# Folding the softmax division of a last attention layer into the products that turn its exponentials

## The edit

There are three parts. First, in the last layer VectorE makes the reciprocals of a pair's two columns of sums as soon as both exponentials are there, GpSimd multiplies the identity by them to two 128x128 diagonals, and TensorE turns each block of exponentials by a product with the diagonal, not by a transpose; the widened reciprocals, their turn and copy and the last multiplication are gone, and ScalarE copies the values out. Second, in layers 1 and 2 ScalarE and VectorE split the queries straight from the bank, with the scale moved into the exponential. Third, the first product waits for three smaller transfers, the rest have semaphores of their own, and the products with zeros (at the start and ahead of layer 1's first row) are gone.

```diff
-FIRST_W = (("ident", P), ("mean", P), ("centre", P), ("q0", P), ("k0", P), ("v0", P))
+FIRST_W = (("q0", P), ("k0", P), ("v0", P), ("ident", P), ("mean", P), ("centre", P))
...
-        scale = at(Step("DVE", "q_scale", bias, r, after=[pe], b=b), tick)
-        low = at(Step("ACT", "q_lo", r, after=[scale], b=b), tick)
-        split = at(Step("DVE", "q_split", r, after=[low], b=b), tick)
-        before = [scale]
+        low = at(Step("ACT", "q_lo", bias, r, after=[pe], b=b), tick)
+        split = at(Step("DVE", "q_split", bias, r, after=[low], b=b), tick)
+        before = [split]
...
-        val = at(Step("PE", "values3", i, 1, after=[rec, begin], b=s.b), PROBS3[-1].tick + 4)
-        turn = at(Step("ACT", "recip_turned", i, after=[val] + back, b=s.b), 0)
-        norm3 = at(Step("DVE", "normalise3", i, after=[turn], b=s.b), 0)
+        val = at(Step("PE", "values3", i, 1, after=[begin], b=s.b), PROBS3[-1].tick + 4)
+        out3 = at(Step("ACT", "attention3", i, after=[val], b=s.b), val.tick + 1)
...
-            sp.dma_start(w1_sb[:, :], first_w).then_inc(loaded, 16)
-            sp.dma_start(x[:, :], x_t).then_inc(loaded, 16)
-            sp.dma_start(ctx_sb[:, :], ctx_t).then_inc(loaded, 16)
-            sp.dma_start(col_sb[:, :], cols).then_inc(loaded, 16)
+            sp.dma_start(w1_sb[:, 0:2 * P], first_w[:, 0:2 * P]).then_inc(loaded_q, 16)
+            sp.dma_start(x[:, :], x_t).then_inc(loaded_q, 16)
+            sp.dma_start(col_sb[:, :], cols).then_inc(loaded_q, 16)
+            sp.dma_start(ctx_sb[:, :], ctx_t).then_inc(loaded_ctx, 16)
+            sp.dma_start(w1_sb[:, 2 * P:], first_w[:, 2 * P:]).then_inc(loaded, 16)
...
             def turned_probs(item):
-                pe.wait_ge(exp3_done, n0 + 2)
+                pe.wait_ge(diagonals_made, n0 // 2 + 1)
                 for n in (n0, n0 + 1):
                     for c in range(SK // P):
-                        mm = pe.transpose(ps_t[:, 2 * (item.m % T_SLOTS) + n - n0, c * P:(c + 1) * P],
-                                          probs3[:, n % PROBS_RING, c * P:(c + 1) * P], w("ident"))
+                        mm = pe.matmul(ps_t[:, 2 * (item.m % T_SLOTS) + n - n0, c * P:(c + 1) * P],
+                                       probs3[:, n % PROBS_RING, c * P:(c + 1) * P], diagonals[:, n0 // 2 % 2, n - n0, :],
+                                       start=True, stop=True)
...
-                for qt in range(2 * part):
-                    mm = pe.transpose(o[:, SQ + qt * P:SQ + (qt + 1) * P], recip_wide[:, i % 2, qt, :], w("ident"))
...
-            pe.wait_ge(zeros_made, 1)
-            keep_warm(12, ps_o[:, 0, :])
-            pe.wait_ge(loaded, 16 * N_FIRST)
+            pe.wait_ge(loaded_q, 16 * N_QUERIES)
...
+            def reciprocals(n):
+                k = n // 2
+                dve.wait_ge(exp3_done, n + 2)
+                if k >= 8:
+                    dve.wait_ge(diagonals_made, k - 7)
+                dve.reciprocal(recip3[:, n % 16:n % 16 + 2], row_sum3[:, n % 16:n % 16 + 2]).then_inc(recips_made, 1)
...
+            def diagonal(n):
+                k = n // 2
+                if k >= 2:
+                    pool.wait_ge(turn_full, PROBS3[k - 2].m + 1)
+                pool.wait_ge(recips_made, k + 1)
+                pool.tensor_tensor(diagonals[:, k % 2, :, :], w("ident").unsqueeze(1).to_broadcast([P, 2, P]),
+                                  recip3[:, n % 16:n % 16 + 2].unsqueeze(2).to_broadcast([P, 2, P]),
+                                  ALU.mult).then_inc(diagonals_made, 1)
```

More of the change, by code:

```diff
@@ L38 @@
                   ("bqs", SG), ("scs", SG), ("bks", SG), ("bks_lo", SG), ("bos", 1), ("box", 1), ("bfc", 1),
-                  ("bvs", 2), ("bvx", 2), ("bv3", PAIRS), ("bqx", SG), ("bkx", 1),
+                  ("bvs", 2), ("bvx", 2), ("bv3", PAIRS), ("bqx", SG), ("bqx_lo", SG), ("bkx", 1),
                   ("b12", 2 * CH), ("b3", 1), ("g1", 1), ("e1", 1), ("g2", 1), ("e2", 1), ("g3", 1), ("e3", 1),
@@ L118 @@
 MOVED = [0, 0]
-LONG = ("silu_exp", "silu_log", "silu_recip", "q_lo", "q_split", "q_scale", "ffn_bias", "ffn_gate", "sums", "sum_log",
+LONG = ("silu_exp", "silu_log", "silu_recip", "q_lo", "q_split", "ffn_bias", "ffn_gate", "sums", "sum_log",
         "sum_recip", "silu_product")
@@ L305, in last_layer @@
             PROBS3.append(item)
-        first_at = cur - 1
-        before = [VALUES3[i - 2][1]] if i >= 2 else []
-        rec = at(Step("DVE", "recips", i, after=before, b=s.b), max(first_at + 3, max(PV_AT) + 1))
         begin = at(Step("PE", "values3", i, 0, after=last, b=s.b), PROBS3[-1].tick + 2)
-        val = at(Step("PE", "values3", i, 1, after=[rec, begin], b=s.b), PROBS3[-1].tick + 4)
-        back = [VALUES3[i - 2][2]] if i >= 2 else []
-        turn = at(Step("ACT", "recip_turned", i, after=[val] + back, b=s.b), 0)
-        norm3 = at(Step("DVE", "normalise3", i, after=[turn], b=s.b), 0)
-        norm3.tick = turn.tick = val.tick + 1
-        VALUES3[i] = (rec, val, norm3)
-        last = [norm3]
+        val = at(Step("PE", "values3", i, 1, after=[begin], b=s.b), PROBS3[-1].tick + 4)
+        out3 = at(Step("ACT", "attention3", i, after=[val], b=s.b), val.tick + 1)
+        VALUES3[i] = (begin, val, out3)
+        last = [out3]
         if p == PAIRS - 2:
-            FC0[s.b] = at(Step("PE", "fc", 0, after=[norm3] + last_glue, b=s.b), norm3.tick + 1)
+            FC0[s.b] = at(Step("PE", "fc", 0, after=[out3] + last_glue, b=s.b), out3.tick + 1)
             last_glue[:] = [FC0[s.b]]
-    return cur, norm3
+    return cur, out3
 _cur = 1
@@ L493, in program @@
         neg_mask = sb("neg_mask", [P, B * 2, SK], BF16)
-        dist_b = sb("dist_b", [P, 2, SQ], BF16)
+        (dist_b, biased), (diagonals,) = in_turn(
+            [("dist_b", [P, 2, SQ], BF16), ("biased", [P, 2, SQ], BF16)], [("diagonals", [P, 2, 2, P])])
         ident_b = sb("ident_b", [P, P], BF16)
@@ L509, in program @@
             [("k_high", [P, NC], F32R), ("k_low", [P, NC], F32R)], [("biased3", [P, 2, SK]), ("probs3", [P, PROBS_RING, SK])])
-        (q_tiles,), (q3_0, turned_a, recip_wide, recip_turned, spare, q3_1) = in_turn(
+        (q_tiles,), (q3_0, turned_a, spare, q3_1) = in_turn(
             [("q_tiles", [P, B, 2, SG, 2, SQ], F32R)],
             [("q3_0", [P, PAIRS, SQ]), ("turned_a", [P, TURNED_RING // 2, SK]),
-             ("recip_wide", [P, 2, 2, P]), ("recip_turned", [P, 2, SQ]), ("spare", [P, 2 * SK]), ("q3_1", [P, PAIRS, SQ])])
+             ("spare", [P, 4 * SK]), ("q3_1", [P, PAIRS, SQ])])
         (mask_u8,), (hidden,) = in_turn([("mask_u8", [P, B * 2, SK], U8)], [("hidden", [P, CH * SQ])])
         neg_max3, row_sum3 = sb("neg_max3", [P, 16]), sb("row_sum3", [P, 16])
-        recip_small = sb("recip_small", [P, 2, 4])
+        recip3 = sb("recip3", [P, 16])
         scratch = sb("scratch", [P, 2, 2 * SQ])
@@ L521, in program @@
         ones2, ident_r = sb("ones2", [P, P], F32R), sb("ident_r", [P, P], F32R)
-        biased = sb("biased", [P, 2, SQ], BF16)
         probs = sb("probs", [P, RING, 2, 2, SQ])
@@ L529, in program @@
         c_sq = c_rstd = kf
-        nothing = biased[:, :, :].rearrange("p t q -> p (t q)")
         k_stack = ctx_n[:, :].rearrange("p (g n) -> p g n", g=SG)
@@ L561, in program @@
         ps_g = bank("ps_g")
-        loaded = sem("loaded")
+        loaded_q, loaded_ctx, loaded = sem("loaded_for_queries"), sem("loaded_context"), sem("loaded")
         loaded_early = sem("loaded_early")
@@ L577, in program @@
         recips_made = sem("reciprocals_made")
+        diagonals_made = sem("diagonals_made")
         q_zeroed, k_zeroed = sem("query_tiles_zeroed"), sem("key_tiles_set")
@@ L582, in program @@
         k_back = [sem(f"keys_back_{b}") for b in range(B)]
-        zeros_made = sem("zeros_made")
         k_moved = [sem(f"keys_moved_{b}") for b in range(B)]
@@ L591, in program @@
         stored = sem("stored")
-        N_FIRST, N_EARLY, N_REST = 4, 2, 1
+        N_QUERIES, N_EARLY, N_REST = 3, 2, 1
         MOVED_BY = {("s", 0): 64, ("x", 0): 128, ("2", 0): 192, ("s", 1): 0, ("x", 1): 64, ("2", 1): 128}
@@ L681, in _ @@
         def _(pe):
-            def keep_warm(n, to):
-                for i in range(n):
-                    pe.matmul(to, nothing[:, 0:P], nothing[:, :], start=True, stop=True)
             def row(r):
@@ L696, in row @@
                     if s.layer == "s":
-                        if s.b == g.g == 0:
-                            keep_warm(12, to)
                         pe.wait_ge(k_moved[s.b], 32)
@@ L789, in turned @@
                 elif item.kind in ("k0", "kx", "k2", "c_centre"):
+                    if item.kind == "k0":
+                        pe.wait_ge(loaded_ctx, 16)
                     if item.kind == "kx":
@@ L803, in turned @@
                     src = ctx_n if item.kind == "v2" else ctx_sb
+                    if item.kind == "v0":
+                        pe.wait_ge(loaded, 16)
                     if item.kind == "vx":
@@ L895, in turned_probs @@
```

(73 more changed lines are left out.)

## The computation

```python
# last layer; layers 0 to 2 are attention layers of their own, with feed-forward parts
qh = (q @ Wq + bq).reshape(B, Lq, H, D)        # H = 16, D = 64, Lq = 256, Lk = 512
kh = (k @ Wk + bk).reshape(B, Lk, H, D)
vh = (v @ Wv + bv).reshape(B, Lk, H, D)
attn = jnp.einsum('bqhd,bkhd->bhqk', qh, kh) / temperature
attn = jnp.where(mask[:, None, :, :], -jnp.inf, attn)
attn = jax.nn.softmax(attn, axis=-1)
out = jnp.einsum('bhqk,bkhd->bqhd', attn, vh).reshape(B, Lq, H * D)
out = out @ Wfc + bfc
out = out + q                                   # then a layer norm
```

## The kernel as it stood

| | |
|---|---|
| time, median of 3 runs | 458.12 us (456.13 to 458.66) |
| profiled execution, its own time | 457.85 us |
| span in the profile | 456.1 us |
| TensorE products busy | 404.9 us (89%) |
| VectorE busy | 285.6 us (63%) |
| ScalarE busy | 242.5 us (53%) |
| GpSimd busy | 37.7 us (8%) |
| chain that ended last, TensorE's share | 71% |

### Profiler output for the unedited kernel

The page is one execution under the profiler, slowest core; times in us unless marked ns, Lnnn a source line. Parts: engine busy times, 40 slices in busy tenths (PEclk is TensorE's granted clock), DMA queues, the critical chain, the costliest instruction groups (busy, mean ns, idle before and its releaser), DMA issues.

```text
span 456.1 us, 6644 instructions
## 1 busy us (share of the span) xinstructions
PE 404.9 (89%) x2305; PEld 233.5 (51%) x2306; DVE 285.6 (63%) x694; ACT 242.5 (53%) x421; POOL 37.7 (8%) x29
## 2 busy tenths in 40 slices
PE   7898798869789989888999899888899999999984
PEld 2577455645445456344554445545355556555552
DVE  6552857678878878234775667874545866576741
ACT  2242365545646665563656466538565476466541
POOL 9942005000000000000000000000000000000000
PEclk9998999999989999899999899999999999999997
DMA  8704500441610320016000100000000000000000
GB/s 299 308 1 111 164 4 1 110 92 35 96 37 11 63 35 0 3 46 95 1 0 1 46 0 2 1 0 2 0 0 2 1 0 2 1 13 0 2 2 12
DMA packets 8897, 18.24 MB, mean 40 GB/s; under 512 B 1552, under 2 KB 6672, under 8 KB 8208
## 3 DMA queue, kind: packets, MB, share of 16 engines
q1 hardware_dynamic: 8864, 17.81, 15.3%
HBM read 11.12 MB, written 2.36 MB: 30 GB/s over the span
## 4 chain that ended last, share of the span: by engine, by line
PE 71%; DVE 12%; ACT 9%; issue 5%; DMA 1%; SPq 0%; DVEq 0%; ACTq 0%
PE ps_o L844 8%; PE ps_r L721 7%; PE ps_t L899 6%; PE ps_r L718 6%; PE ps_t L761 6%; PE ps_o L916 6%; DVE row_max L955 4%; PE ps_t L812 4%; PE ps_t L817 3%; PE ps_g L877 2%; ACT probs L1142 2%; PE ps_g L885 2%; PE ps_g L860 2%; PE ps_t L797 2%; PE ps_g L888 2%
## 5 line engine op out<-in xcount | busy, mean ns | idle before, releaser
L955 DVE TENSOR_REDUCE row_max<-ps_r 128x1 f32<-128x512 f32 x132 | 88.1, 684 | 28.2 <-PE ps_r L721 22.7
L721 PE MATMUL ps_r<-k_tiles,q_tiles 128*128 128x512 f32 (+1 forms) x192 | 85.5, 466 | 15.6 <-DVE row_max L955 9.2
L1142 ACT ACTIVATE probs<-ps_t 128x1024 f32<-128x1024 f32 x66 | 67.3, 1019 | 40.2 <-PE ps_t L761 34.3
L1241 ACT ACTIVATE probs<-biased,neg_max 128x512 f32<-128x512 f32 x64 | 46.2, 722 | 36.3 <-DVE neg_max L969 36.3
L721 PEld LDWEIGHTS ps_r<-k_tiles,q_tiles 128*128 128x128 f32 x192 | 36.5, 193 | 46.5 <-DVE row_max L955 25.9
L761 PE MATMUL ps_t<-q_tiles,k_tiles 128*128 128x512 f32 x160 | 56.3, 433 | 4.0 <-ACT probs L1142 3.9
L969 DVE CUSTOM_DVE_ANT_0 biased<-ps_r,neg_mask 128x512 f32<-128x512 f32 x64 | 41.7, 687 | 18.6 <-PE ps_r L718 17.4
L899 PEld LDWEIGHTS ps_t<-w_sb,probs 128*128 128x128 f32 x256 | 28.0, 140 | 22.7 <-issue 12.1
L761 PEld LDWEIGHTS ps_t<-q_tiles,k_tiles 128*128 128x128 f32 x160 | 29.4, 193 | 17.8 <-ACT probs L1142 8.8
L899 PE MATMUL ps_t<-w_sb,probs 128*128 128x128 f32 x256 | 34.2, 277 | 4.1 <-ACT probs L1241 3.5
L959 DVE CUSTOM_DVE_ANT_0 biased<-ps_r,dist_b 128x256 bf16<-128x256 f32 x64 | 25.1, 419 | 13.6 <-PE ps_r L721 12.6
(11 more groups left out here) (156 smaller groups left out, 605.0 us busy)
## 6 DMA issues: line engine op xcount, KB each, us to landing
w_sb<-rest_w SPq DMA_DIRECT2D x1, 4224.0 KB, 16.9
k_tiles<-k_dram_x SPq DMA_DIRECT2D x16, 128.0 KB, 5.7
q_tiles<-hidden SPq DMA_DIRECT2D x32, 64.0 KB, 2.0
k_tiles<-k_dram SPq DMA_DIRECT2D x16, 128.0 KB, 4.9
q_tiles<-hidden SPq DMA_DIRECT2D x8, 128.0 KB, 3.4
k_tiles<-ctx_n SPq DMA_DIRECT2D x4, 256.0 KB, 4.0
w_sb<-early_w SPq DMA_DIRECT2D x1, 832.0 KB, 6.7
ctx_sb<-ctx_t SPq DMA_DIRECT2D x1, 512.0 KB, 4.4
```

Of the source, the lines that this page charges most:

```text
L721: pe.matmul(to[:, 0:s.keys], q_tiles[:, s.b, r.hp, g.g, r.j, q], k_tiles[:, s.b, r.hp, g.g, 0:s.keys], start=True, stop=True).then_inc(row ...
L955: dve.tensor_reduce(to, src[:, 0:SK], AX.X, ALU.max, negate=True).then_inc(row_free, 1)
L1142: ins = act.activation(to.rearrange("p c j q -> p (c j q)"), flat, ACT.Exp)
L1241: act.activation(probs3[:, u.n % 3, :], biased3[:, u.n % 2, :], ACT.Exp, bias=neg_max3[:, u.n % 16:u.n % 16 + 1], scale=-1.0, accum_out=ro ...
```

## Forecast, written ahead of the run

The prediction took TensorE as the last layer's limit, busy 19.89 of 20 us. From 458 us it added 17 net (products +24, turns -7), 6 for the wait, and took off 3: 478 us, range 467 to 490 us.

## Measured

The kernel now needs 7.9% more time.

The changed kernel takes 493.8 us (median of 4 runs, 490.25 to 496.35) against 457.43 us of the kernel before: the ratio is 1.079, with a 95% interval of 1.0714 to 1.0866. That is 36.4 us slower, outside the range of 467 to 490 us. The profiled execution took 490.25 us, with a span of 488.3 us.

A forecast was written before the change was run, and what follows sets the result against it.

The forecast's parts named there:

- the charge for the wait: Last layer, ahead of each turning: TensorE waiting for reciprocal and diagonal costs 0.2 us a pair on average, +6 us.
- the term for the products: Last layer's turning: eight fp32 products take 1.78 us against 1.03 us for transposes, 0.75 us more for 32 pairs, +24 us.
- the gain at the start: Kernel start: the first product need not wait for a transfer landing 5.56 us after issue; perhaps 2 us gained.
- TensorE limits the last layer: Last layer, 380 to 400 us: TensorE busy 19.89 of 20 us, so added or removed work is paid almost one for one.
- The turns of the widened reciprocals: Last layer: their removal saves TensorE 0.44 us for each of 16 head pairs, -7 us.
- The loop over reciprocal and diagonal: Last layer, one turning's end to the next's start: some 2.5 us, against about 2.1 us of TensorE work; +6 us.
- That TensorE always has 2.1 us of work in the gap: Last layer, between turnings: TensorE has about 2.1 us of rows and values to do.
- That projections fill the gaps: Last layer, between turnings: projections fill part of TensorE's wait, so only 0.2 us a pair is counted on average.
- Start, query split and end: Outside the last layer's turning: perhaps 2 us from the earlier first product, about 1 us from query split and end; -3 us.
- a loss from a colder TensorE: Kernel start: without the warming products a colder TensorE loses part of the perhaps 2 us gained; no size of its own.

## Looking back

### Why the prediction had the direction right and the size wrong

The kernel became slower mainly because eight transposes of each pair's exponentials became eight fp32 products on an engine that was already the limit, and second because TensorE now waits for a reciprocal and a diagonal ahead of each turning. Three kernels show it; each leaves the last layer's division out and was timed beside a kernel before of 455.16 us. With transposes put back and the wait kept, the kernel took 465.66 us, 1.0232 of the kernel before, where the full change takes 1.079: the products cost 5.6% or 25 us there, and 27.2 us without the wait (475.5 less 448.33). With the products kept and the wait taken away it took 475.5 us, 1.0453: the wait costs 3.4% or 15 us, and 17.3 us with transposes (465.66 less 448.33). With both taken away it took 448.33 us, 6.8 us under the kernel before. The step of the prediction that failed is the charge for the wait, +6 us where the wait rose by 13.4 us (4.1 to 17.5 us); the term for the products was sized too small beside it, +24 us where the turning took 30.3 us more (34.2 to 64.5 us), and the gain at the start did not come.

- **TensorE limits the last layer: right.** It was busy for 19.89 of the 20 us between 380 and 400 us before, and what was added came out in the time.
- **The products with diagonals, forecast at +24 us: the mechanism was right, the term too small.** The forecast took one row for each rate, from its start to the next work: 1.78 us for eight products, from the first layer's values, and 1.03 us for eight transposes. Those same products take 1.86 us the second time (36.24 to 38.10 us in the kernel before). In the last layer, with no wait ahead and the values behind, eight products take 1.98 us and eight transposes 1.02 us; the rows are of the changed kernel without the wait, and of the one without the wait and with transposes:

```profile
383.83 2.05 PE L890 MATMUL ps_t<-w_sb,probs 128*128 128x128 f32 x16
385.81 0.44 PE L907 MATMUL ps_o<-turned_a,vals 128*64 128x256 f32 x2
```

```profile
379.93 1.09 PE L890 MATMUL ps_t<-w_sb,probs 128*128 128x128 f32 x8
380.95 1.08 PE L906 MATMUL ps_o<-turned_a,vals 128*64 128x256 f32 x8
```

  That is 0.96 us a pair, 31 us in 32 pairs. Both rates depend on what follows: over all 32 turnings the mean is 1.92 us in the kernel after and 1.00 us in the kernel before, idle time left out. Part of the cost is given back where it hides another wait: without the diagonals' wait TensorE stands 1.9 us ahead of products and 3.8 us ahead of transposes.
- **The turns of the widened reciprocals, forecast at -7 us: right.** Their group took 7.0 us, and the kernel with both costs gone is 6.8 us faster than the kernel before.
- **The loop over reciprocal and diagonal, forecast at +6 us: the loop was right, its charge was not.** The forecast had 2.5 us from one turning's end to the next one's start against 2.1 us of work; measured are 2.51 and 2.15 us. It then charged 0.2 us a pair, since projections were to fill part of the gap. In the trace seven of the 32 turnings do not wait and 16 wait 0.36 us, 5.8 us in all: so far the charge was right. The other nine wait between 0.71 and 1.89 us, 11.7 us in all, and for these the forecast had nothing. With the 4.1 us that TensorE already waited there before, the rise is 13.4 us.
- **That TensorE always has 2.1 us of work in the gap: a step that failed.** In four of the nine turnings the loop is again 2.50 to 2.51 us, but TensorE has only 1.1 to 1.8 us to do in it, so they wait 0.71 to 1.42 us, 4.3 us together. Here there are scores and no values:

```profile
342.10 1.13 PE L704 MATMUL ps_r<-keys_low,q 64*128 64x512 f32 x4
344.61 2.02 PE L890 MATMUL ps_t<-diagonals,probs 128*128 128x128 f32 x16 [1.38 <-POOL diagonals L1267]
```

- **That projections fill the gaps: the other step that failed.** Some do, but two also lengthen them, because VectorE goes through its program in order. The two longest waits, 1.89 us each and 3.8 us together, are of this kind. This is the first:

```profile
353.55 0.19 ACT L1231 ACTIVATION_READ_ACCUMULATOR probs<-biased,neg_max 128x1 f32 x1
...
356.13 1.13 PE L875 MATMUL ps_g<-x,w_sb 128*128 128x256 f32 x4
357.31 0.88 DVE L1084 TENSOR_SCALAR q<-ps_g,col_sb 128x256 f32<-128x256 f32 x2 [2.05 <-PE ps_g L875]
358.10 0.15 DVE L982 RECIPROCAL recip<-row_sum 128x2 f32<-128x2 f32 x1
...
358.40 0.61 POOL L1267 TENSOR_TENSOR diagonals<-w_sb,recip 128x256 f32<-128x256 f32 x1 [9.47 <-DVE recip L982]
...
359.15 2.02 PE L890 MATMUL ps_t<-diagonals,probs 128*128 128x128 f32 x16 [1.89 <-POOL diagonals L1267]
```

  The sums were there at 353.74 us, but VectorE's program has the bias of the next batch's queries ahead of the reciprocal, and that waits for TensorE's projection. The reciprocal starts at 358.10 us, the turning 1.89 us late. What TensorE does in the gap is here what the reciprocal waits for. The last three of the nine wait 3.6 us together: the first turning of the layer (1.72 us), one where ScalarE has work of a layer norm ahead of the pair's copy and exponential (1.17 us), and one whose diagonal starts late (0.71 us).
- **Start, query split and end, forecast at -3 us: wrong, the gain is nil for the first two.** With the earlier start and the query split alone the kernel took 455.25 us against 455.16 us, ratio 0.9991 (0.9955 to 1.0028). The first product starts 3.64 us earlier, but it takes 2.07 us instead of 1.13, and the next two 3.78 us instead of 1.88, with TensorE idle ahead of them where products with zeros had run for 5.30 us; these two also wait 0.44 us for the context. The forecast had named a loss from a colder TensorE and put it too low: the slower products give back 2.84 of the 3.64 us, and the first scores start only 0.19 us earlier. The granted clock reads 1.00 in the first 8 us of both traces, so it does not show the reason of the slower products; what the trace shows is what the engine did before. At the end something small is gained: where ScalarE copies the values out, TensorE waits 0.9 us in all ahead of the output projection, and 1.8 us before.

Put together with what was measured: +30.3 us for the products, +13.4 us of wait, -7.0 us of turns, nothing for the rest, +36.7 us against 36.4 us between the medians and 36.7 us between the last layers of the two traces. These terms are read from busy and idle times that overlap a little, so that they meet the total to a tenth is in part luck. The forecast had +24, +6, -7 and -3, that is +20 us.

The Trainium skill, Perfetto Trace Analysis, section Transposes, says to use the transpose where one is meant and not an ordinary matmul, since transposes skip the arithmetic. The times here agree with that advice, 1.02 us for eight transposes against 1.98 us for eight products; what the array skips no run here shows. The Trainium skill, FP8 and Floating Point Precision, section TensorE Precision Notes, says that a true fp32 product takes four passes through the array; the trace shows two instructions for each product (512 in place of 256), and the passes inside one instruction no run here shows.

### What to carry to other kernels

A scaling folded into a transpose by multiplying with a diagonal was not free in fp32 here: eight transposes of 1.02 us became eight products of 1.98 us. So count it on the engine that is the limit before counting what VectorE saves. Where a short side step (here 0.17 us of reciprocal and 0.61 us of diagonal) is put between producer and consumer, add up the whole loop with its hand-overs, compare it with the least work that the waiting engine has in between, not only with the usual, and look for work that stands ahead of the side step in an in-order program and waits for that same engine. Take a rate for a new operation from several rows of the same shape, and look at what follows them: one row gave 1.78 us here, the next of its kind 1.86 us, and the mean in the last layer was 1.92 us.

### What the runs showed that was not expected

The two costs nearly add. In the traces, from the last layer's first scores to the end, the kernel with neither cost takes 145.0 us. The products alone add 27.2 us to it, the wait alone 18.0 us, and both together 44.4 us, 0.8 us less than the sum. The latency was not hidden by making the limit slower: a regular period waits 0.36 us with products and with transposes, since the turning is a part of the same loop.

GpSimd's 128x256 product took 0.61 us in all 32 cases. Its start came 0.14 us after the reciprocal's end in a regular period (399.90 to 400.04 us), but 0.48 us after it in the sixteenth (395.10 to 395.58 us), which makes the wait 0.71 us in place of 0.36. With transposes put back, and with the wait taken away, it is again the sixteenth that starts late, by 0.47 and 0.50 us, and no other comes later than 0.18 us. So it belongs to that place in the program; what causes it was not tried and stays open.
